# Finer steps for the preparation of x, a buffer of its own for the first evacuation, and the row-sum strips loaded from ScalarE's queue

## The edit

The preparation of a tile was one step T; it becomes separate steps: L (load), X (statistics, normalise, high half), Y (low half, transposes), S (sums on GpSimd), H (halves of the sums), Z (last weight store), each with a place of its own among the energy units and the feed-forward tiles. In batch element 0 eight tiles have a buffer from the start instead of four. The weight steps W stand one by one. The first evacuation of a pair writes a buffer `t1` instead of a half of the pair's output rows and stands one product earlier, with another wait. The strips of the row sums (`nat`) are loaded from ScalarE's queue, where they came from SyncE's. The loads of lora_b move behind step A. Some waits are changed accordingly. No matmul, no store and no load is added or removed.

```diff
-    order = [[("T", t) for t in range(6)], []]
+
+
+    steps = {name: [] for name in ("start", "f", "u0", "u1")}
+    steps["start"] = "X0 X1 X2 Y0 X3 Y1 X4 Y2".split()
+    steps["u0"] = {0: "X5 Y3", 1: "Y4", 2: "S0 Y5", 3: "H0 S1 X6", 4: "L8 L9 X7 Y6 A0 S2", 5: "Y7 H1", 6: "L10 L11 W0 H2", 7: "W1 X8",
+                   8: "W2 X9 Y8", 9: "W3 Y9 S3", 10: "W4 H3", 11: "W5 X10", 12: "W6 X11 Y10 S4", 13: "W7 Y11 H4 L12 L13", 14: "S5",
+                   15: "H5 L14 L15 Z0", 16: "X12", 17: "X13 Y12", 18: "Y13", 19: "X14 S6", 20: "X15 Y14", 21: "Y15 H6", 22: "S7", 23: "H7"}
+    steps["u1"] = {4: "X6", 5: "X7 Y6 A0", 6: "W0 Y7", 7: "W1 S3 X8", 8: "W2 H3 X9 Y8 L10 L11", 9: "W3 Y9", 10: "W4 S4 X10", 11: "W5 H4 X11 Y10",
+                   12: "W6 Y11 L12 L13", 13: "W7 S5", 14: "H5", 15: "L14 L15 Z0", 16: "X12", 17: "X13 Y12", 18: "Y13 S6", 19: "X14", 20: "X15 Y14",
+                   21: "Y15 H6", 22: "S7", 23: "H7"}
+    steps["f"] = {3: "L0 L1 L2 L3", 4: "X0", 5: "X1 Y0", 6: "X2 Y1", 7: "X3 Y2 S0", 8: "Y3 H0", 9: "S1 L4 L5", 10: "X4 H1", 11: "X5 Y4 L6 L7",
+                  12: "Y5", 13: "S2", 14: "H2", 15: "L8 L9"}
+    prepare = {29: "Q0", 30: "Q1", 31: "Q2", 33: "Q3", 36: "Q4", 37: "Q5", 38: "Q6"}
+
+    def named(text):
+        return [(one[0], int(one[1:])) for one in text.split()]
+
+    order = [named(" ".join(steps["start"])), []]
     for b in range(NB):
-        for u, (j, c) in enumerate(units):
-            order[b].append(("U", u))
-            if j < 12 and c == j // 4:
-                if j == 3:
-                    order[b].append(("A", 0))
-                if 2 <= j <= 7:
-                    order[b].append(("T", j + 4))
-                if 4 <= j <= 8:
-                    order[b] += [("W", w) for w in ((0,), (1,), (2, 3), (4, 5), (6, 7))[j - 4]]
-                if 9 <= j <= 10:
-                    order[b] += [("T", 2 * j - 6), ("T", 2 * j - 5)]
-            order[b] += {25: [("T", NT)], 29: [("Q", 0)], 30: [("Q", 1)], 31: [("Q", 2)], 33: [("Q", 3)],
-                         36: [("Q", 4)], 37: [("Q", 5)], 38: [("Q", 6)]}.get(u, [])
+        for u in range(NU):
+            order[b] += [("U", u)] + named(steps[f"u{b}"].get(u, "")) + named(prepare.get(u, ""))
+    beside_feed = [named(steps["f"].get(i, "")) for i in range(NT)]
...
+        def x_rows(b, t):
+            if b == 0 and 4 <= t < 8:
+                return as32(vmem[:, t // 2 + 2, t % 2 * 2048:t % 2 * 2048 + 2048])
+            return xbuf[t % 4]
...
+        def t1(pp):
+            return as32(xm(pp // NP, 60, 2))
...
-                if t >= 4:
-                    sp.wait_ge(th_done, g - 3)
-                    sp.wait_ge(tle_done, g // 2 - 1)
-                    sp.wait_ge(tlo_done, g // 2 - 1)
+                if t >= (4 if b else 8):
+                    old = g - (8 if b == 0 and t < 12 else 4)
+                    sp.wait_ge(th_done, old + 1)
+                    sp.wait_ge(tle_done, old // 2 + 1)
+                    sp.wait_ge(tlo_done, old // 2 + 1)
...
-                sp.dma_start(xbuf[t % 4], x_tiles[g]).then_inc(x_dma[t % 4], DMA)
+                sp.dma_start(x_rows(b, t), x_tiles[g]).then_inc(x_dma[t % 8], DMA)
...
-                sp.wait_ge(xh_done, g + 1)
+                if g >= 4:
+                    sp.wait_ge(xt_dma[t % 4], 2 * DMA * uses(g - 4, 4))
...
-            def step_t(b, t):
-                if t < NT:
-                    turn_x(b, t)
-                if 2 <= t and t + 2 < NT:
-                    load_x(b, t + 2)
-
-            for t in range(4):
+            def step(b, kind, n):
+                if kind == "L":
+                    load_x(b, n)
+                if kind == "Y":
+                    turn_x(b, n)
+                if kind == "Z":
+                    store_split(b, NK - 1)
+
+            for t in range(8):
...
-                load_nat(b * NT + 1)
...
-                    load_nat(g)
...
-                    if p + 1 < NP:
-                        load_nat(g + 3)
...
-            def step_t(b, t):
-                if t == 0:
-                    stats_x(b, 0)
-                    stats_x(b, 1)
-                if t < 2:
-                    stats_x(b, t + 2)
-                if t < NT:
-                    low_x(b, t)
-                if t and t % 2 == 0:
-                    low_sums_odd(b, t // 2 - 1)
-                if 2 <= t and t + 2 < NT:
-                    stats_x(b, t + 2)
+                nc.vector.tensor_tensor(v_sum(q, 1), x_rows(b, t), v_sum(q, 0), ALU.subtract).then_inc(tlo_done, 1)
+
+            def step(b, kind, n):
+                if kind == "X":
+                    stats_x(b, n)
+                if kind == "Y":
+                    low_x(b, n)
+                if kind == "H":
+                    low_sums_odd(b, n)
...
-                    nc.vector.tensor_tensor(first[:, hi], ps, first[:, lo], ALU.add).then_inc(evac_dve, 1)
+                    nc.vector.tensor_tensor(first[:, hi], ps, t1(pp), ALU.add).then_inc(evac_dve, 1)
                 if k == 2:
-                    nc.vector.tensor_tensor(first[:, lo], ps, first[:, lo], ALU.add).then_inc(evac_dve, 1)
+                    nc.vector.tensor_tensor(first[:, lo], ps, t1(pp), ALU.add).then_inc(evac_dve, 1)
...
+                if b == 0 and t in (8, 10):
+                    act.wait_ge(tle_done, t // 2 - 1)
+                    act.wait_ge(tlo_done, t // 2 - 1)
...
-                    act.wait_ge(x1_done, 2 * pp)
-                nc.scalar.activation(c_rows(2 * pp)[:, 0:BANK], pv_bank(7 * pp), ACT.Copy).then_inc(evac_act, 1)
+                    act.wait_ge(evac_dve, 7 * pp - 5)
+                nc.scalar.activation(t1(pp), pv_bank(7 * pp), ACT.Copy).then_inc(evac_act, 1)
+
+            def load_nat(g):
+                b, t = g // NT, g % NT
+                if place(g):
+                    act.wait_ge(esum_done, place(g))
+                if place(g) % NT == 0:
+                    act.wait_ge(et_min, (b + 1) * NV)
+                    for which, count in stored(est_dma, 3, (b + 1) * NU) + stored(ets_dma, 2, (b + 1) * NV):
+                        act.wait_ge(which, count)
+                act.dma_start(nat, e_mem[b * NT:(b + 1) * NT, :, t, :].rearrange("j p n -> p j n")).then_inc(nat_dma, DMA)
...
-                        if k == 2:
+                        if k == 1:
                             evacuate_first(pp)
...
+                        if k == 1 and p == 0:
+                            load_nat(g + 1)
                         if p + 1 < NP:
                             if k == 1:
                                 copy_row_min(pp + 1)
...
                                 exponentials(pp + 1, k - 2)
                         if k == 2:
                             row_sum(g + 1)
+                            load_nat(g)
                         if k == 5:
                             row_sum(g)
+                            if p + 1 < NP:
+                                load_nat(g + 3)
```

More of the change, by code:

```diff
@@ L255, in f_bank @@
             return 4 + 2 * (g % 2) + c
-        x_dma = [sem(f"x_dma{n}") for n in range(4)]
+        x_dma = [sem(f"x_dma{n}") for n in range(8)]
         xt_dma = [sem(f"xt_dma{n}") for n in range(4)]
@@ L443, in load_strips @@
                     sp.dma_start(strip(pp, i), e_mem[b * NT + 2 * p + i].rearrange("p j n -> p (j n)")).then_inc(strip_dma[pp % 2], DMA)
[L445 to L453, removed]
             def load_raw(g):
@@ L517, in _ @@
             sp.dma_start(gamma_b[:, :], gamma.rearrange("(a n) -> a n", a=1).to_broadcast([P, 1])).then_inc(const_dma, DMA)
-            for a in range(NA):
-                sp.dma_start(b_raw[:, :, a * R:(a + 1) * R], lora_b[a].rearrange("(t p) r -> p t r", p=P)).then_inc(b_dma, DMA)
             for b in range(NB):
                 for kind, n in order[b]:
[L522 to L525, removed]
+                    step(b, kind, n)
                     if kind == "U":
@@ L529, in _ @@
                     if kind == "A":
+                        if b == 0:
+                            for a in range(NA):
+                                sp.dma_start(b_raw[:, :, a * R:(a + 1) * R], lora_b[a].rearrange("(t p) r -> p t r", p=P)).then_inc(b_dma, DMA)
                         load_adapter(b)
@@ L575, in _ @@
                         load_x1(f + i + 3)
[L576 to L580, removed]
+                    for kind, n in beside_feed[i] if b == 0 else ():
+                        step(1, kind, n)
                     if i:
@@ L733, in stats_x @@
                 g = b * NT + t
-                dve.wait_ge(x_dma[t % 4], DMA * uses(g, 4))
+                dve.wait_ge(x_dma[t % 8], DMA * uses(g, 8))
                 if g >= 4:
                     dve.wait_ge(x_small, g - 3)
-                row_stats(XN, g, xbuf[t % 4], 4, x_stats)
+                row_stats(XN, g, x_rows(b, t), 4, x_stats)
             def low_x(b, t):
@@ L741, in low_x @@
                 dve.wait_ge(xh_done, g + 1)
```

(50 more changed lines are left out.)

## The computation

```python
def attn(x, gamma):                       # x: 2 x 2048 x 1024, f32
    energy = einsum('bit,bjt->bij', x, x)
    attention = softmax(max(energy, -1) - energy)
    return gamma * einsum('bij,bjt->bit', attention, x) + x

def ffn(x, weight, bias, lora_A, lora_B, starts):   # 1024 -> 1024, rank 16
    y = einsum('bsd,od->bso', x, weight) + bias
    # per batch element an adapter is chosen by starts: + x A^T B^T
    return y + where(use_lora, lo, 0)

x = x + layernorm(attn(layernorm(x), gamma))
return x + layernorm(ffn(layernorm(x), ...))
```

## The kernel as it stood

| | before |
|---|---|
| median of 3 runs | 1670.95 us (1669.32 to 1671.09) |
| the profiled execution's own time | 1669.45 us |
| span of its trace | 1667.7 us |
| TensorE matmul busy | 1405.6 us, 84% |
| VectorE busy | 867.8 us, 52% |
| ScalarE busy | 525.9 us, 32% |
| GpSimd busy | 684.9 us, 41% |
| DMA | 250.31 MB, mean 150 GB/s |
| granted TensorE clock, mean | 0.916 |

### Its profile

One profiled execution on the slowest core, in us unless ns is written; L12 is line 12 of the kernel. 1 busy time (PEld: TensorE's weight loads), 2 busy tenths in 40 slices (PEclk: granted clock), 3 DMA queues, 4 the chain that ended last, 5 costly groups with the idle time before them and its releaser, 6 DMA issues.

```text
span 1667.7 us, 18165 instructions
## 1 busy us (share of the span) xinstructions
PE 1405.6 (84%) x6880; PEld 680.2 (41%) x6880; DVE 867.8 (52%) x1220; ACT 525.9 (32%) x532; POOL 684.9 (41%) x696
## 2 busy tenths in 40 slices
PE   2376969999898988996696677999989998989997
PEld 1153535544343433442244334455434443434443
DVE  4442333367777765554334423333777777654333
ACT  4242321243333333143223212212333333332332
POOL 6443130345555551355433432313455555513333
PEclk8686989999999999997897779899999999999999
DMA  6565443444444446585645644444444444465663
GB/s 143 138 182 187 160 130 121 155 159 152 151 152 152 152 151 196 132 202 137 140 127 132 161 147 127 124 135 131 159 152 152 152 151 152 151 202 130 159 154 114
DMA packets 287543, 250.31 MB, mean 150 GB/s; under 512 B 145280, under 2 KB 248704, under 8 KB 282848
## 3 DMA queue, kind: packets, MB, share of 16 engines
q1 hardware_dynamic: 287456, 249.15, 50.7%
HBM read 135.86 MB, written 79.69 MB: 129 GB/s over the span
## 4 chain that ended last, share of the span: by engine, by line
PE 22%; DVE 11%; POOL 6%; ACT 5%; DMA 3%; issue 3%; SPq 1%; ACTq 0%; POOLq 0%; DVEq 0%
PE banks L594 21%; DVE bn L727 3%; DMA smem<-in_L_attn_x 2%; ACT smem L1070 2%; POOL xmem L1234 1%; DVE xmem L859 1%; DVE smem L869 1%; DVE coef L854 1%; POOL xmem L1240 1%; POOL xmem L1233 1%; DVE xmem L823 1%; DVE xmem L818 1%; ACT xmem L1045 1%; PE banks L616 1%; ACT xmem L1058 1%
## 5 line engine op out<-in xcount | busy, mean ns | idle before, releaser
L594 PE MATMUL banks<-vmem,xmem 128*128 128x512 f16 x2688 | 610.1, 390 | 53.4 <-ACT xmem L1064 53.4
L594 PE MATMUL banks<-xmem 128*128 128x512 f16 (+4 forms) x2400 | 440.0, 346 | 53.4 <-DVE vmem L811 38.5
L594 PEld LDWEIGHTS banks<-vmem,xmem 128*128 128x128 f16 x2688 | 268.0, 100 | 389.2 <-issue 93.6
L594 PE MATMUL banks<-xmem,vmem 128*128 128x512 f16 x1440 | 322.3, 387 | 37.8 <-DVE vmem L893 33.1
L594 PEld LDWEIGHTS banks<-xmem 128*128 128x128 f16 (+1 forms) x2400 | 226.1, 104 | 246.3 <-issue 43.0
L594 PEld LDWEIGHTS banks<-xmem,vmem 128*128 128x128 f16 x1440 | 142.6, 99 | 217.2 <-issue 49.0
L823 DVE TENSOR_TENSOR xmem<-xmem 128x1024 f16<-128x1024 f32 x112 | 157.0, 1402 | 140.6 <-ACT xmem L1058 140.6
L1058 ACT ACTIVATE xmem<-xmem 128x1024 f16<-128x1024 f32 x112 | 116.4, 1047 | 167.0 <-POOL xmem L1240 112.2
L727 DVE BATCH_NORM_STATS2 bn<-smem 128x6 f32<-128x512 f32 x128 | 82.3, 685 | 127.9 <-DMA smem<-in_L_attn_x 126.5
L1034 ACT ACTIVATE smem<-banks 128x512 f32<-128x512 f32 (+3 forms) x72 | 37.7, 523 | 306.7 <-PE banks L616 306.6
L772 DVE TENSOR_SCALAR_CACHE_REDUCE smem<-banks 128x512 f32<-128x512 f32 (+2 forms) x80 | 48.3, 607 | 159.4 <-PE banks L594 159.0
(11 more groups left out here) (94 smaller groups left out, 1317.1 us busy)
## 6 DMA issues: line engine op xcount, KB each, us to landing
smem<-in_L_attn_x SPq DMA_DIRECT2D x64, 512.0 KB, 4.6
xmem<-e_mem SPq DMA_DIRECT2D x32, 1024.0 KB, 7.9
smem<-e_mem SPq DMA_DIRECT2D x32, 1024.0 KB, 6.0
e_mem<-smem SPq DMA_DIRECT2D x104, 256.0 KB, 2.6
x_mem<-smem SPq DMA_DIRECT2D x32, 512.0 KB, 2.9
out_x<-vmem SPq DMA_DIRECT2D x32, 512.0 KB, 5.0
vmem<-x_mem SPq DMA_DIRECT2D x30, 512.0 KB, 4.1
xmem<-w_mem SPq DMA_DIRECT2D x4, 2048.0 KB, 9.9
```

Of the source, the lines that this page charges most:

```text
L594: mm = nc.tensor.matmul(ps, left[u], right_[v], start=first and n == 0, stop=last and n == 2)
```

## A guess before measuring

TensorE, 84% busy, was taken to set the end, its waits almost directly kernel time. Gains of 45 + 40 + 30 + 15 less 5 made 125 us, so 1671 - 125 = 1546 us, range 1505 to 1605 us.

## On the chip

Faster: a run takes 6.0% less time than it did.

| | before | after |
|---|---|---|
| median | 1671.02 us (1669.32 to 1672.26) | 1570.16 us (1569.25 to 1570.96) |
| ratio | | 0.9397, interval 0.9381 to 0.9413 |
| span of the trace | 1667.7 us | 1569.2 us |
| granted TensorE clock, mean | 0.916 | 0.957 |

The kernel is 100.9 us faster; 125 us were forecast. First TensorE's waits, the view of the earlier trace rows, in the kernel after (us, times, longest us).

What follows compares the result with a forecast made beforehand.

Steps and rivals of the forecast that it cites:

- the ones on the preparation of x: Energy and feed-forward stages: TensorE's waits shrink by 40 us in the first batch, 30 us in the second, 15 us in feed-forward.
- the one on the attention stages: Attention stages: 45 us gained by the first evacuation's new buffer, perhaps 5 us lost by strip loads on ScalarE's queue.
- First energy stage: 40 us forecast: First batch's energy units: 40 us less TensorE wait for energy copies and weight tiles, with less preparation ahead in VectorE's order.
- Second energy stage: 30 us forecast: Second batch's energy units: 30 us less wait for energy copies and weight tiles; the first six tiles were ready before.
- Feed-forward beside the second batch's preparation: 15 us forecast: Feed-forward: 15 us of TensorE's 33.1 us wait go, as the work beside it spreads over twelve steps instead of six.
- 45 us forecast from the evacuation's own buffer: Attention stages: TensorE's 53.4 us wait for ScalarE's first evacuation goes nearly whole, since it no longer waits for VectorE's residual; 45 us.
- 5 us of loss forecast: Row-sum strips on ScalarE's queue, 32% busy: near nothing, perhaps 5 us lost where it waits for the last stores.
- The way to slower: ScalarE held for its strips' landing, 192 us, half reaching TensorE, spread giving only 60 us: 1707 us; slower given 0.04.

## Review

### Why the prediction was right, and where it was not

The forecast was 1546 us with a range of 1505 to 1605; 1570.16 us were measured, 100.9 us less than before where 125 were forecast. The direction and the range held. The terms did not: the ones on the preparation of x were too small, 85 us in all where about 117 us came, and the one on the attention stages was wrong outright: their two edits were to gain 40 us together and cost 16.5. That the total came within 24 us is luck in part, for the two errors, 32 us one way and 56 us the other, go against each other. Ratios below are to the kernel before, timed beside each kernel on the same chip.

- **Main cause of the gain: the spread of x's preparation, with its eight buffers.** With it alone, and the evacuation and the row-sum loads as before, the kernel takes 1550.6 us, ratio 0.9298 (0.9281 to 0.9315), about 117 us less than the kernel before it. In the changed kernel TensorE's waits behind the energy copies fell from 90.5 to 3.4 us, behind the weight tiles from 38.5 to 4.5 us, and in the feed-forward from 33.1 to 8.4 us, and the granted clock of the energy stages rose from 0.85 and 0.86 to 0.93 and 0.91 with most of the pauses gone.
- **First energy stage: 40 us forecast, 56.1 us measured.** The mechanism was the one named: the first copy stood behind six whole steps of preparation in VectorE's order. With the coarse order put back on eight buffers (six whole tiles with their sums ahead of the first energy unit) the wait for that copy was 22.6 us again, the stage took 311.2 us instead of 274.8, and the kernel 1603.42 us, ratio 0.9607 (0.9577 to 0.9638); so the order gives 36.4 us. The forecast named the eight loads but gave them no price. VectorE had waited 63.8 us for tiles of x in this stretch, because their buffers came free only after the sums, and waits 4.6 us now (9.4 us with the coarse order on eight buffers). The 19.7 us beyond the order come with the buffers and the stage's other edits, which were not taken apart.
- **Second energy stage: 30 us forecast, 28.6 us measured.** TensorE's waits for energy copies and weight tiles, 30.2 and 24.1 us in this stage before, fell to 1.4 and 4.2 us, and a new wait of 10.3 us for the adapter's low half came up. No run varied this stage alone.
- **Feed-forward beside the second batch's preparation: 15 us forecast, 27.2 us measured.** The mechanism was right and the term too small: the 33.1 us of wait fell to 8.4 us, not to half. This stage's steps were not varied alone, so that the longer spread did it is read from the traces and not isolated.
- **Attention stages: 45 us forecast from the evacuation's own buffer. This is the step that failed.** It read TensorE's 53.4 us of wait for the first evacuation as time of the kernel, because TensorE is the busiest engine over the span. TensorE was not what paced the stage. The pairs go at the period of a ring of dependences: exponentials and row sum on ScalarE, sums on GpSimd, copies on ScalarE, then VectorE's statistics and residuals, and the next pair's subtraction of the minimum, which the next exponential waits for. A pair took 42.53 us before, and TensorE's 7 products only 7 x 5.3 = 37 us. The difference must show as a wait somewhere, and it stood at the evacuation. With the evacuation freed, TensorE waited 68.4 us at five later evacuations instead; with it undone in the changed kernel the wait of 69.3 us returned, the period stayed at 43.77 us against 43.76, and the kernel took 1573.97 us against 1570.16. With VectorE's statistics taken over 576 of the 1024 columns, 1.88 us a pair less, the period fell by 1.89 us, the two attention stages by 25.7 us together and the kernel to 1538.18 us. That VectorE's statistics and ScalarE's row sums are on the ring is shown by runs; GpSimd's part is read from the waits (ScalarE waits 7.35 us a pair for its sums) and was not varied.
- **The row-sum loads on ScalarE: 5 us of loss forecast; about 12 us measured by the ratios, 15 us by the medians, and 23 us beside the old evacuation.** ScalarE is busy 34% of the span, but its row sums are on the ring. Each load is issued behind the row sum that frees its buffer, and the engine's next instruction starts 0.59 us later (2.58 us after the row sum's start, for 1.99). Twice a pair that is the 1.2 us by which the period rose. With the loads back on SyncE's queue the period was 42.55 us and the kernel took 1555.36 us, ratio 0.9327 (0.9313 to 0.9341) against 0.9397 (0.9381 to 0.9413). With the evacuation as before, the same loads cost 23 us: 1573.97 us against 1550.6. Of the forecast's shortfall this term is the smaller part; the larger is the evacuation's 45 us. The Trainium skill (DMA: Bandwidth & Descriptors, Issuing engines are not separate DMA queues) says that issuing from several engines saves only the sequencer's time to issue. The runs agree as far as the transfer goes: the strips landed in 6.0 us from either queue. Here the time to issue, with the wait ahead of it, was moved from a queue with slack to an engine on the ring.
- **What the evacuation's buffer is worth.** Beside the loads on ScalarE it is worth about 7 us by the ratios (0.9440 to 0.9397) and 4 us by the medians; with the loads on SyncE it is worth nothing (0.9298 without it, 0.9327 with it; 1550.6 and 1555.36 us, at the edge of the noise). In both cases the attention stages are 4 to 7 us shorter with it (331 and 333 us against 328; 343 against 337), and the feed-forward stages behind them 4 to 6 us longer (180 and 180 us against 187 and 184; 180 and 179 against 184 and 183). TensorE reaches the feed-forward earlier and waits there longer for its first turned tiles, 5.4 us against 3.3 in the second one; that is about half of the 3.8 us. What sets the rest was not tried.
- **A new wait that cost nothing.** The changed order makes TensorE wait 19.0 us for lora_b. Loaded early again, the wait is gone and the kernel takes 1568.89 us, ratio 0.9402 against 0.9397: TensorE waits for other steps instead.
- **The way to slower**, in which ScalarE is held for the whole landing of its strips and the kernel takes 1707 us, did not happen: it is held for 0.59 us a load, not 6.0.

### What to carry to other kernels

Before a wait of the busiest engine is counted as time to be won, compare the stage's period with that engine's work in it; where the period is longer, some ring through the other engines paces it, and removing one wait moves the rest to the next place. Find the ring by following one iteration through the engines, and keep DMA issues that wait for a result off any engine on it, however idle the engine looks over the span. Where a forecast has several terms, measure them apart: a total that comes near can hide two large errors. Where in-order engines prepare work for later beside work for now, place each small step by when it is needed, with buffers enough that loads do not wait for the last use of a tile.

### What the runs showed of the hardware

A load issued from ScalarE behind a row sum that it depends on delays the next instruction of ScalarE by 0.59 us (issue itself 0.37 us in the trace), and the transfer is no faster or slower: 1024 KB landed in 6.0 us from SyncE's and from ScalarE's queue. The mean granted clock of the attention stages rose from 0.95 to 0.98 when TensorE's pauses were cut from one of up to 5.9 us a pair into several of at most 2.9 us, although the pauses together were longer (68.4 us for 53.4). With the evacuation alone put back, at the same period, it was 0.94 with 69.3 us of pauses of up to 5.8 us. The higher clock gave the period no time back (43.76 us against 43.77), since the ring paced the stage. With most of the energy stages' long pauses gone their mean clock rose from 0.85 to 0.93 and from 0.86 to 0.91.
